# A graph kernel's second-layer values as weighted sums of rows, and the receivers' new-state input summed in PSUM

## What was changed

In the second layer, the logits stage reads its rows in place, without a staging copy, and no longer stores the transposed rows; the rows of the near end are stored in the stage after the first layer, and the value stage loads them back for the far end. The value stage takes the form of the first layer's, with 64 features: per group of four tiles two weightings of 1,024 elements on VectorE, one addition, eight transposes, and products that accumulate two pairs of heads. Two large buffers change places (`r1` and `r2`).

```diff
-        def gat_values(l):
+        def gat_values1():
...
             def pe_(pe):
-                        for d in range(2):
-                            for t in range(2):
-                                rows = slice(HF * t, HF * t + HF)
-                                m = mm(ps[:, 2 * (j % 2) + t, :].rearrange("p (f d h) -> p d f h", d=2, h=HEADS)[:, d],
-                                       ht[slot][rows, j // 2, j % 2, d, :], wt[rows, W_XW[l]:W_XW[l] + 256],
-                                       start=True, stop=True)
-                        m.then_inc(s_mm, 1)
+                def product(g):
+                    pe.wait_ge(s_ut, g + 1)
+                    past(pe, s_y, g - 1)
+                    for t in range(4):
+                        for j in range(2):
+                            m = mm(ps[:, 4 + g % 2, t * HF:(t + 1) * HF], mix_t[g % 2][:, (2 * t + j) * P:(2 * t + j + 1) * P],
+                                   wt[:, W_XW[1] + 2 * j * HF:W_XW[1] + 2 * j * HF + HF], start=j == 0, stop=j == 1)
+                    m.then_inc(s_mm, 1)
...
+                    for c in range(8):
+                        w = tr(ps[:, 2 * (g % 2) + c // 4, c % 4 * P:(c % 4 + 1) * P], mix[g % 2][:, c * P:(c + 1) * P],
+                               ident)
+                    w.then_inc(s_tr, 1)
...
             def dve_(dve):
-                    v.tensor_reduce(y64[:, :, bass.ds(b * BT + 2 * j, 2)].rearrange("p f t -> p t f"),
-                                    prod[g].rearrange("p (t f u) -> p t f u", t=2, f=HF),
-                                    AX.X, ALU.add).then_inc(s_y, 1)
...
+                def weighed(g, buf, rows, d, done):
+                    v.tensor_tensor(buf[g % 2].rearrange("p (t h f) -> p t h f", h=HEADS, f=HF),
+                                    rows.unsqueeze(2).broadcast_to([P, 4, HEADS, HF]),
+                                    alv[:, 4 * g:4 * g + 4, d, :].unsqueeze(3).broadcast_to([P, 4, HEADS, HF]),
+                                    ALU.mult).then_inc(done, 1)
...
+                    v.tensor_tensor(mix[g % 2], mix[g % 2], own[g % 2], ALU.add).then_inc(s_u, 1)
```

```diff
         def new_input(...):
             nc.vector.scalar_tensor_tensor(out=e_u[p], in0=ps[:, 2, 0:n], scalar=col(C_BHHN),
                                            in1=e_r[p], op0=ALU.add, op1=ALU.mult).then_inc(s["dc"], 1)
-            dve.wait_ge(s["dc"], dc)
-            dve.wait_ge(s["mm"], 4 * w + 4)
-            nc.vector.tensor_tensor(e_u[p], e_u[p], ps[:, inp, 0:n], ALU.add).then_inc(s["u"], 1)
...
         def dst_pe(pe, m):
                     def turn():
-                        pe.wait_ge(s["u"], w + 1)
...
                     def r_z():
                         pe.wait_ge(s["at"], w + 1)
+                        if m or not isinstance(b, int) or p:
+                            pe.wait_ge(s["n"], w)
...
                     def new():
                         mm(ps[:, 2, 0:n], gate(W_HH, 2), h, start=True, stop=True).then_inc(s["mm"], 1)
-                        pe.wait_ge(s["rz"], 2 * w + 1)
-                        mm(ps[:, 0, 0:n], gate(W_IH, 2), e_at[p], start=True, stop=True).then_inc(s["mm"], 1)
-                return parts(0) + parts(1) + [None]
+                        pe.wait_ge(s["rz"], 2 * w + 2)
+                        mm(ps[:, 1, 0:n], gate(W_IH, 2), e_at[p], start=True, stop=False)
+                    def whole():
+                        pe.wait_ge(s["dc"], 3 * w + 1)
+                        mm(ps[:, 1, 0:n], ident, e_u[p], start=False, stop=True).then_inc(s["mm"], 1)
...
+                return [turn0, r_z0, new0, between, r_z1, new1, whole1]   # between: whole0, turn1
...
         def dst_act(act, m):
-                        act.wait_ge(s["u"], w + 2)
-                        a(e_n[p], e_u[p], ACT.Tanh, bias=col(C_BIHN)).then_inc(s["n"], 1)
+                        act.wait_ge(s["mm"], 4 * w + 4)
+                        a(e_n[p], ps[:, 1, 0:n], ACT.Tanh, bias=col(C_BIHN)).then_inc(s["n"], 1)
...
         def dst_dve(dve, m):
-                return [None, None] + parts(0) + [None] + parts(1)
+                return [None, None, first0, None, second0, first1, second1]
```

More of the change, by code:

```diff
@@ L108, in build @@
         agg_tab = dram("agg_tab", (EP + P, XF), F32)
-        ht_dram = [dram(f"ht_dram{l}", (EB, P, QB * 512), F32) for l in range(2)]
+        h1r_dram = dram("h1r_dram", (EB, P, BT * HF), F32)
         h0d_dram = dram("h0d_dram", (EB, P, QB * 256), F32)
@@ L206, in build @@
         out_done = sem("out_done")
+        rows_kept = sem("rows_kept")
         agg_stored, put_out = sem("agg_stored"), sem("put_out")
@@ L242, in prep_dve_ @@
             v.memset(dcol(D_EPS), EPS)
-            turned = r3[:, 2 * T:2 * T + 256].rearrange("p (f h) -> p f h", h=HEADS)
             dve.wait_ge(ld, 64)
-            for t in range(2):
-                rows = slice(HF * t, HF * t + HF)
-                m = v.tensor_copy(turned[rows],
-                                  wt[rows, W_XW[1] + 256 * t:W_XW[1] + 256 * t + 256]
-                                  .rearrange("p (h f) -> p f h", h=HEADS))
+            for j in range(2):
+                m = v.tensor_copy(wt[HF:P, W_XW[1] + 2 * j * HF:W_XW[1] + 2 * j * HF + HF],
+                                  wt[HF:P, W_XW[1] + 256 + (2 * j + 1) * HF:W_XW[1] + 256 + (2 * j + 2) * HF])
             m.then_inc(prep_dve, 1)
-            dve.wait_ge(prep_dve, 1)
-            v.tensor_copy(wt[:, W_XW[1]:W_XW[1] + 256], turned.rearrange("p f h -> p (f h)"))
             dve.wait_ge(prep_pe, 1)
@@ L910, in carry_pe @@
             ntl["pe_d"] += 1
-        y64_of = [x_[:, 0:T * HF].rearrange("p (f t) -> p f t", t=T) for x_ in (r2, r1)]
-        y64 = y64_of[1]
+        y64_of = [x_[:, 0:T * HF].rearrange("p (f t) -> p f t", t=T) for x_ in (r2, r2)]
         rows64 = r1[:, 0:T * HF].rearrange("p (t f) -> p t f", f=HF)
-        xg = r1[:, 0:T * HF].rearrange("p (d t f) -> p d t f", d=2, f=XF)
+        xg = r2[:].rearrange("p (d t f) -> p d t f", d=2, f=XF)
         SB = BT * XF
-        x1rows = r2[:, 0:T * XF].rearrange("p (t f) -> p t f", f=XF)
+        x1rows = r1[:, 0:T * XF].rearrange("p (t f) -> p t f", f=XF)
         stg = [stage[:, s * BT * HF:(s + 1) * BT * HF] for s in range(2)]
@@ L1021, in gat_logits0, with gat_logits1, past @@
             return sp_, pe_, act_, dve_, sems
[L1023 to L1028, removed]
+        def gat_logits1():
+            sems = phase_sems("g1", "inh0 inh1 tr ht lg l12")
+            s_inh = sems[0:2]
+            s_tr, s_ht, s_lg, s_l12 = sems[2:]
             phase_over(sems)
-            ahead_ht = 2 * l
+            def past(eng, done, n):
+                if n > 0:
+                    eng.wait_ge(done, n)
@@ L1032, in sp_ @@
             def sp_(sp):
[L1033 to L1060, removed]
+                for b in range(EB):
+                    past(sp, s_lg, QB * (b - 1))
+                    sp.dma_start(ht[b % 2][:, :, :, 1, :], h1d_dram[b].rearrange("p (q h c) -> p q h c", q=QB, h=2))\
+                        .then_inc(s_inh[b % 2], 16)
@@ L1062, in pe_ @@
             def pe_(pe):
                 mm, tr = nc.tensor.matmul, nc.tensor.transpose
[L1065 to L1071, removed]
-                        for h in range(2):
[L1073 to L1090, removed]
-                        else:
[L1092 to L1097, removed]
@@ L1099, in pe_, with logits @@
-                loop(pe, EB, body)
+                def logits(b, q):
+                    pe.wait_ge(s_ht, QB * b + q + 1)
+                    past(pe, s_l12, b - 1)
+                    for h in range(2):
+                        o = ps[:, 4 + b % 2, (2 * q + h) * 24:(2 * q + h) * 24 + 24]
+                        mm(o, ht[b % 2][:, q, h, 0, :], dv[:, D_RS[1]:D_RS[1] + 24], start=True, stop=False)
+                        m = mm(o, ht[b % 2][:, q, h, 1, :], dv[:, D_RD[1]:D_RD[1] + 24], start=False, stop=True)
+                    m.then_inc(s_lg, 1)
@@ new lines, in pe_ @@
+                for b in range(EB):
+                    pe.wait_ge(h1_in, b + 1)
+                    for q in range(QB):
+                        past(pe, s_ht, QB * b + q - 1)
+                        for h in range(2):
+                            first = (b * BT + 4 * q + 2 * h) * HF
+                            t = tr(ps[:, q % 2, h * P:(h + 1) * P], r1[:, first:first + P], ident)
+                        t.then_inc(s_tr, 1)
+                        if q == 0:
+                            pe.wait_ge(s_inh[b % 2], 16 * (b // 2) + 16)
+                        else:
+                            logits(b, q - 1)
+                    logits(b, QB - 1)
@@ L1101, in act_ @@
             def act_(act):
                 a = nc.scalar.activation
-                def body(b, half, slot):
-                    act.wait_ge(s_free, b + 1)
+                for b in range(EB):
                     for q in range(QB):
                         act.wait_ge(s_tr, QB * b + q + 1)
```

(186 more changed lines are left out.)

6 lines of the change are left out of this document (1 added, 5 removed).

## The computation

```python
xh = (h @ W.T).reshape(N, H, C)                  # H = 4 heads, C = 64; twice, L = 2
alpha_s = jnp.sum(xh * a_src[None], axis=-1)
alpha_d = jnp.sum(xh * a_dst[None], axis=-1)
e = jax.nn.leaky_relu(alpha_s[src] + alpha_d[dst], NEG_SLOPE)
...
out = jax.ops.segment_sum(xh[src] * alpha[:, :, None], dst, num_segments=N)
h = h + jax.nn.relu(_layer_norm(jnp.mean(out, axis=1) + b, g, lb))
...
for _ in range(STEPS):                           # STEPS = 4
    msg = jnp.einsum('eij,ej->ei', edge_mats, h[nbr])
    agg = jax.ops.segment_sum(msg, dst, num_segments=n_atoms)
    # the gated cell of (agg, h):
    r = jax.nn.sigmoid(i_r + h_r)
    z = jax.nn.sigmoid(i_z + h_z)
    n = jnp.tanh(i_n + r * h_n)
    h = (1.0 - z) * n + z * h
```

## The kernel as it stood

| What | Before |
|---|---|
| Time, median of 3 runs | 4692.73 us (4691.14 to 4694.77) |
| Profiled execution: its own time | 4700.55 us |
| Profiled execution: span | 4698.7 us |
| TensorE busy | 3487.7 us (74%) |
| VectorE busy | 3347.7 us (71%) |
| GpSimd busy | 3181.5 us (68%) |
| ScalarE busy | 1770.9 us (38%) |
| Granted TensorE clock, mean | 0.791 |
| HBM read / written | 112.10 MB / 139.37 MB |

### Its profile

How to read it: one execution, slowest core, us unless ns; L and a number is a source line. 1 busy time by engine, 2 the same in 40 slices (tenths; PEclk the granted TensorE clock), 3 DMA queues, 4 the chain that set the end, 5 groups by cost and what they waited for, 6 DMA issues and landing times.

```text
span 4698.7 us, 40464 instructions
## 1 busy us (share of the span) xinstructions
PE 3487.7 (74%) x11204; PEld 1812.9 (39%) x11204; DVE 3347.7 (71%) x4041; ACT 1770.9 (38%) x2747; POOL 3181.5 (68%) x3166
## 2 busy tenths in 40 slices
PE   7999997846788726757888886887787777877640
PEld 4444443734333623423333333333333332433320
DVE  5897665078777138984787775996998799699740
ACT  3666665324665200025666664113112211311230
POOL 7777777774777777407777777755674766677276
PEclk9999998568999555578999998558777876877675
DMA  5333343312311531112111114005741771474000
GB/s 112 110 109 109 123 117 97 101 22 68 109 58 45 174 104 48 47 36 83 39 49 44 33 26 42 29 5 43 37 36 43 32 36 32 49 36 38 32 13 12
DMA packets 214701, 279.34 MB, mean 59 GB/s; under 512 B 89813, under 2 KB 145205, under 8 KB 211973
## 3 DMA queue, kind: packets, MB, share of 16 engines
q0 software_dynamic: 102592, 65.70, 17.5%
q1 hardware_dynamic: 111940, 211.70, 13.9%
HBM read 112.10 MB, written 139.37 MB: 54 GB/s over the span
## 4 chain that ended last, share of the span: by engine, by line
DVE 27%; PE 25%; issue 21%; POOL 17%; ACT 7%; DMA 3%; DVEq 1%; SPq 0%; ACTq 0%; POOLq 0%
POOL r L2686 8%; PE ps L627 8%; DVE r L1969 5%; POOL h_tab L2668 4%; POOL out L2668 4%; DVE r L1387 2%; DVE r L1268 2%; DVE r L1873 2%; DVE r L1850 2%; ACT r L1803 2%; PE ps L1943 1%; ACT r L1786 1%; DVE r L1846 1%; PE ps L965 1%; DVE r L790 1%
## 5 line engine op out<-in xcount | busy, mean ns | idle before, releaser
L2686 POOL DMA_INDIRECT r<-agg_tab,small x588 | 570.0, 969 | 367.7 <-issue 197.3
L2715 POOL DMA_INDIRECT r<-x_in,r x392 | 408.7, 1043 | 129.2 <-issue 119.1
L2660 POOL DMA_INDIRECT r<-x_tab,small x392 | 398.4, 1016 | 130.4 <-issue 129.0
L1724 PE MATMUL ps<-r,wt 128*128 128x512 f32 x496 | 287.9, 664 | 137.8 <-ACT r L1795 136.6
L2668 POOL DMA_INDIRECT x_tab<-r,small x196 | 203.0, 1036 | 218.6 <-ACTq L1544 156.5
L1943 PE MATMUL ps<-l,stage 32*128 32x512 f32 x1176 | 332.8, 892 | 10.7 <-DVE alpha L1961 10.3
L1846 DVE TENSOR_TENSOR r<-r 128x512 f32<-128x512 f32 x248 | 171.9, 693 | 189.1 <-ACT r L1786 188.4
L1803 ACT ACTIVATE r<-r,wt 128x512 f32<-128x512 f32 x248 | 179.0, 722 | 310.7 <-DVE r L1873 310.7
L1961 DVE TENSOR_TENSOR alpha<-ps,r 128x1024 f32<-128x1024 f32 x196 | 237.8, 1213 | 80.4 <-PE ps L1943 55.5
L1738 PE MATMUL ps<-r,wt 128*128 128x512 f32 x496 | 278.8, 646 | 21.3 <-DVE r L1856 21.3
L2668 POOL DMA_INDIRECT h_tab<-r,small x196 | 209.5, 1069 | 117.6 <-issue 62.1
(11 more groups left out here) (389 smaller groups left out, 8655.5 us busy)
## 6 DMA issues: line engine op xcount, KB each, us to landing
h_tab<-r SPq DMA_DIRECT2D x49, 512.0 KB, 3.9
r<-x_in SPq DMA_DIRECT2D x49, 256.0 KB, 3.0
x_tab<-stage SPq DMA_DIRECT2D x49, 256.0 KB, 4.1
x1d_tab<-stage SPq DMA_DIRECT2D x49, 256.0 KB, 4.3
r<-x1d_tab SPq DMA_DIRECT2D x49, 256.0 KB, 2.7
ht_dram<-r SPq DMA_DIRECT2D x7, 1792.0 KB, 7.8
r<-ht_dram SPq DMA_DIRECT2D x7, 1792.0 KB, 7.7
agg_tab<-stage SPq DMA_DIRECT2D x21, 448.0 KB, 2.5
```

The lines of the kernel that those rows point to most:

```text
L1724: mm(ps[:, 2 * s, :], gate(W_HH, 1), gx[par][s] if m < n else gh[s], start=True, stop=True)\
L2660: nc.gpsimd.indirect_dma_start(rows(t), None, table, bass.IndirectOffsetOnAxis(ap=index(t), axis=0)).then_inc(done, 16)
L2686: nc.gpsimd.indirect_dma_start(rows(t), None, table, bass.IndirectOffsetOnAxis(ap=index(t), axis=0)).then_inc((got_even, got_odd)[t // BT ...
L2715: nc.gpsimd.indirect_dma_start(rows_x[:, t, d * XF:(d + 1) * XF], None, x, bass.IndirectOffsetOnAxis(ap=ends[:, t:t + 1], axis=0)).then_in ...
```

## A guess before measuring

It took VectorE to bound the second layer's value stage, before and after. From 4692.7 us it subtracted 61 (value stage), 12 (logits stage's end) and 20 (receivers' blocks) for 4600 us, and predicted 4602 us, between 4582 and 4628.

## Timing with the edit

Run time went down by 2.2%.

The changed kernel takes 4591.74 us (median of 4 runs, 4585.47 to 4595.05) against 4693.33 us before (4691.14 to 4694.77): a ratio of 0.9782, 95% interval 0.9765 to 0.9799, or 101.6 us less. The profiled execution took 4592.7 us, its span is 4590.9 us; before it was 4698.7 us.

What follows compares the result with a forecast made beforehand.

Steps and rivals of the forecast that it cites:

- fewer VectorE passes in the second layer's value stage: Second layer's value stage: 249.40 us becomes 188 us in the first layer's form, 61 us less, all on the path.
- the 3.84 us for a group: Second layer's value stage: pace from the first layer's 96.00 us for 25 groups, scaled to 49 groups, 188 us.
- the danger named as the way to end slower: TensorE at 1.2 GHz: value stage 260 us, receivers' blocks 35 us more, about 4727 us; chance of slower 0.04.
- The end of the logits stage: Second layer's logits stage: staging copy 4.87 us, transposed rows' store 5.84 us and about 1 us hand-over go, 12 us.
- The receivers' cell: Receivers' gate block: VectorE's additions go, 1.1 us in each of 18 overlapped blocks, nothing in three first blocks, 20 us.
- the 1.1 us counted for each block that overlaps with messages: Receivers' gate block: gain in each of 18 overlapped blocks, where the additions that go took 1.24 us a block.
- has a whole message group to hide in: Receivers' gate block: TensorE's identity product and the tanh from PSUM are hidden behind a message group.
- nothing late there: Second layer's value stage: GpSimd is not behind, as it worked 124.13 of the 249.40 us.

## Review

### Why the prediction was right, and where it missed

The forecast was 4602 us, between 4582 and 4628; 4591.74 us were measured, inside the range and 10 us below the value. Part of that closeness is luck: in one of the three terms two errors cancelled, and another term was too small where a third was too large.

**The main cause: fewer VectorE passes in the second layer's value stage.** It was forecast at 61 us, from the first layer's stage of the same form, and the stage took 66 us less in the traces (249.40 to 183.30 us). VectorE went over 1,024 elements 196 times before and 147 times after, at 1.21 to 1.23 us each, and its busy time in the stage fell by 56 us (229.28 to 172.98). The other 10 us are idle time (20.1 to 10.3 us): most of the old stage's was the pair of product and reduction waiting on itself again and again. Two runs show that this engine was the bound. With the old stage's products halved on TensorE (118.97 us of work for 184.98) the stage stayed at 248.20 us, and the kernel at 0.9998 of its time. With one more pass of 1.22 us in each of the new stage's 49 groups, 60 us of work, the stretch grew by 53.5 us in the trace and the kernel's median by 46 us. The mechanism was right, and the term was a little small: the 3.84 us for a group that were taken from the first layer's stage carry that stage's slow beginning, which is spread there over only 25 groups. VectorE was busy for about as long in a group of either stage (87.48 / 25 = 3.50 us and 172.98 / 49 = 3.53 us), and idle for 8.5 us in the whole first stage and 10.3 in the new one, which has twice as many groups. The chain after shows the slow beginning:

```profile
1778.46 3.31 PE ps L1197 x16
1783.47 3.31 PE ps L1197 x16
```

Two groups lie 5.01 us apart there, TensorE at 1.2 GHz (a granted clock of 0.50 from 1772 to 1787 us; eight transposes take 1.98 us at the start, 1.09 later), behind the end of the softmax, where it did nothing for 16 us. Once it was granted 2.4 GHz (1.00 from 1792 us on), a group took 3.55 us. So the danger named as the way to end slower, a TensorE that stays at 1.2 GHz, was real, at 4.42 us for two groups and 5.01 for two more, and it ended there. At 5.01 us for each of 49 groups the stage would have taken 245 us (an estimate from this pair), as long as the old one: by this estimate VectorE bounds the new stage only at the higher clock, and the gain depends on it.

**The end of the logits stage: 12 us forecast, 11.5 us measured, by two errors that cancel.** From the landing of the last gathered rows to the reciprocal of the softmax it took 80.9 us before (1688.74 to 1769.67) and 69.4 us after (1689.05 to 1758.49). The forecast took the staging copy at 4.87 us, the store of the transposed rows at 5.84 us and 1 us of hand-over. In front of TensorE's first transpose 8.4 us went. Before:

```profile
1689.63 0.62 SPq L1037 DMA_DIRECT2D r<-h1d_dram  x1
...
1697.21 0.45 PE L1092 MATMUL ps<-kc,stage 128*128 128x128 f32 x1 [19.78 <-issue]
```

and after:

```profile
1689.15 1.11 PE L1054 MATMUL ps<-kc,r 128*128 128x128 f32 x4 [20.07 <-POOLq L2671]
```

The copy had landed at 1693.77 us, but TensorE started 3.44 us later. The old kernel waits there for a second load too, that of the far end's rows (L1037); the seven loads of this line took 7.5 to 8.2 us from issue to landing, so this one landed at 1697.1 us at the earliest. In the new kernel that load is issued at 1641.64 us, long before the last rows land. At the other end only 3.1 us went: from the last copy of transposed rows by ScalarE to the softmax's first instruction it took 6.8 us before (1709.33 to 1716.13) and 3.7 after (1701.23 to 1704.94), since the last products and ScalarE's copy of the logits stand there now; before, they had run beside the store and were done at 1712.64 us, ahead of its end. So the term is right in sum, and its two sizes are not: 8.4 us where the staging copy was counted at 4.87, and 3.1 us where the store was counted at 5.84.

**The receivers' cell: 20 us forecast, 15 to 17 us measured.** With the old form of this cell alone put back the kernel took 4606.3 us, 14.6 us more; with the new placement of its pieces kept and only VectorE's addition back in place of TensorE's identity product, 4608.6 us, 16.9 us more. So it was the addition, as forecast, and not the order of the pieces. The step that was mis-sized is the 1.1 us counted for each block that overlaps with messages: five blocks went from 204.4 to 199.8 us, 0.92 us each, though VectorE had 1.3 us less to do in each. That the rest "has a whole message group to hide in" may hold for the identity product by itself, but a part of the freed time turns into waiting for TensorE: 11.2 us in five blocks, 8.0 with the addition back. The timeline after shows the longest of these waits in one block:

```profile
3323.20 2.08 PE L2259 MATMUL ps<-nst,wt 128*128 128x512 f32 x2
...
3325.06 1.92 PE L2260 MATMUL ps<-r,wt 128*128 x2
...
3326.77 1.70 PE L2259 MATMUL ps<-nst,wt 128*128 128x512 f32 x2
...
3328.31 1.02 PE L2260 MATMUL ps<-r,wt 128*128 x2
...
3330.81 1.23 DVE L1937 TENSOR_TENSOR alpha<-ps,r 128x1024 f32<-128x1024 f32 x1 [2.64 <-PE ps L1919]
```

The gate products stand ahead of the second message group in TensorE's order, and the same 512 columns take 2.08 us at 1.2 GHz and 1.02 us at 2.4 GHz (the fourth product of this block). While they run slowly, VectorE waits 2.64 us. In a block before with the same products VectorE's longest wait was 1.8 us. Why the clock rises later in some blocks after the change was not tried; in other blocks it rises as early as before.

**What the sum left out.** The three parts make 66 + 11.5 + 15 = 92 to 93 us of the 101.6 measured. The stretch of the first messages took 4 us less in all four traces in which the two large buffers had changed places (247.3 to 247.4) than in the two with the old ones (251.4 and 251.8); the load of the edge attributes on the chain is 17.4 to 17.5 us long there for 21.6 to 21.9. It now goes into the other buffer; whether that is the reason was not tried. The other 5 us are no more than single stretches vary between traces of the same code (the node cells, 697 to 703 us).

**GpSimd has "nothing late there": a step that failed, with no cost to be seen.** The forecast took GpSimd to be no concern beside the value stage. Its scatter of positions there issued its last transfer at 1944 us before and at 2026 us after, although the stage is shorter. The next scatter had waited 156.5 us for ScalarE before; after, it waits only 1.5 us, for the end of the scatter of positions, so that nearly all of GpSimd's spare time at this place is used up. The row gathers after that issued their last at 2820.9 us, just ahead of the last store of the node cells at 2831.5, and that stage took 697.0 us for 701.7 before. The section on the hardware shows where it became slower.

### What to carry to other kernels

Count the passes of the busiest engine over the data, not its instructions or the matmuls saved: where all passes cost the same 1.2 us for 1,024 elements, weighing rows ahead of the product (three passes) beats weighing and reducing what comes after it (four). The work that went to TensorE and ScalarE was free only while TensorE was granted 2.4 GHz: at 1.2 GHz a group took up to 5.01 us, hardly less than before (249.40 / 49 = 5.09 us). When a stage of the same form already runs in the program, take its steady pace for the forecast, 3.55 us for a group here, and add its slow beginning once. Look at every load that an engine waits for at a stage's start, not only at the one on the chain: here the copy that went took 4.87 us, and 8.4 us came off. An addition moved from a busy VectorE into PSUM brought 0.92 us of the 1.3 us that left VectorE, because the next wait, on TensorE, stood close behind it.

### What the runs showed of the hardware

GpSimd's indirect DMAs became slower beside the new work of VectorE, which I had not expected. The scatter of positions beside the value stage, by groups of GpSimd in the same window, before:

```profile
L2655 POOL DMA_INDIRECT pos_tab<-small x196 | 193.1, 985 | 64.5 <-issue 62.1 <-DMA r<-h_tab,small 2.3
```

after:

```profile
L2644 POOL DMA_INDIRECT pos_tab<-small x196 | 275.3, 1405 | 64.4 <-issue 61.8 <-DMA r<-h_tab,small 2.3 <-ACTq L1520 0.3
```

and with the far weighting done twice:

```profile
L2646 POOL DMA_INDIRECT pos_tab<-small x196 | 310.0, 1582 | 64.3 <-issue 62.1 <-DMA r<-h_tab,small 2.2
```

One costs 0.96 us beside VectorE's old stage, whose products read PSUM. In the new stage, at its steady pace, every second one takes 1.96 to 1.97 us and the others 0.97 (in the timeline after, 1.96 us at 1844.09 and 0.97 at 1846.36), and beside VectorE's scans, each 6.67 us long, one takes about as long as a scan, as the timeline after has it:

```profile
1951.77 0.96 POOL L2644 DMA_INDIRECT pos_tab<-small  x1 [0.30 <-issue]
1953.04 6.77 POOL L2644 DMA_INDIRECT pos_tab<-small  x1 [0.31 <-issue]
1960.11 6.28 POOL L2644 DMA_INDIRECT pos_tab<-small  x1 [0.31 <-issue]
...
1979.86 0.95 POOL L2644 DMA_INDIRECT pos_tab<-small  x1 [0.30 <-issue]
```

The scans end at 1978.79 us, and the next DMA is as short as before. Under the weightings as under the scans both inputs of the VectorE instructions lie in SBUF, as the scatter's row numbers do, and with one such pass more in each group the mean of the 196 transfers rose from 1.405 to 1.582 us. VectorE's own passes keep their 1.22 us in the value stage. The Trainium skill, "SBUF — State Buffer", section "SBUF: two separate sides", says that VectorE and GpSimd share one pair of SBUF ports under an exclusive lock for a whole instruction, and that a VectorE instruction with two SBUF inputs counts as a holder against a GpSimd instruction that reads SBUF. On GpSimd's side these traces agree: 0.96 us became 1.97 us under the weightings and 6.28 to 6.77 us under the scans. Why under the weightings only every second transfer is longer, no run here shows.
